# Issuing the edge-feature stores from ScalarE's queue instead of SyncE's in a fused four-layer graph network

## The diff under test

The two stores of a block's edge features are issued by ScalarE, each right behind the four evictions of its half, after a wait for these evictions. SyncE no longer issues them for blocks 0 to 23. The last block's two stores stay with SyncE, at their old place. Sizes, buffers, semaphores and the waits on them elsewhere are the same.

```diff
@@ sp_shadow
                     sp.dma_start(ids_out[d].rearrange("k (j e) -> (k j) e", e=SLOTS), idrow[d % 2])\
                         .then_inc(sem(f"ids_stored{d % 2}"), 16)
-                    if d < NT - 1:
-                        sp_e1(sp, d)
                 if step >= 2:
                     sp_segments(sp, step - 2)
...
-            sp_e1(sp, NT - 1)
+            sp_e1_last(sp)
...
-        def sp_e1(sp, d):
-
+        def sp_e1_last(sp):
+
+            d = NT - 1
             for half, (a, b) in enumerate(((0, 16), (16, SB))):
-                sp.wait_ge(sem("e1_made"), 8 * d + ((4, 8) if d < NT - 1 else (4, 7))[half])
+                sp.wait_ge(sem("e1_made"), 8 * d + (4, 7)[half])
                 sp.dma_start(e1_out[d][:, a * HID:b * HID], e1_buf[:, a * HID:b * HID])\
                     .then_inc(sem(f"e1_stored{half}"), 16)
...
@@ act_e1_half
                 n = len(e1_slots(half, r))
                 A(to[:, r:r + 4 * n - 3:4, :], bank(r, n * HID).rearrange("p (j h) -> p j h", h=HID), ACT.Copy)\
                     .then_inc(sem("e1_made"), 1)
+            act.wait_ge(sem("e1_made"), 8 * d + 4 * half + 4)
+            at = slice(16 * half * HID, (16, SB)[half] * HID)
+            act.dma_start(e1_out[d][:, at], e1_buf[:, at]).then_inc(sem(f"e1_stored{half}"), 16)
```

## The program it belongs to

```python
edge_index = jnp.stack([src, dst])
x = _layernorm(x + _L0_gnn_ref(x, edge_index, ...))
x = _layernorm(x + _L1_gnn_ref(x, edge_index, edge_attr_32, ...))
...
def _L1_gnn_ref(x, edge_index, edge_attr, W1, b1, W2, b2, W3, b3, W4, b4):
    row, col = (edge_index[0], edge_index[1])
    h = jnp.concatenate([x[row], edge_attr], axis=1)
    h = jax.nn.relu(h @ W1 + b1)
    h = h @ W2 + b2
    agg = scatter_mean(h, col, x.shape[0])
    ...
```

## Baseline

| what | before |
|---|---|
| median of 3 runs | 2091.39 us |
| profiled execution, its own time | 2095.73 us |
| its span in the trace | 2094.4 us |
| busy: PE / DVE / ACT | 1366.7 / 1133.6 / 601.6 us |
| stretch 650 to 1033 us: PE / DVE / ACT busy | 285.15 / 249.63 / 222.26 us of 383 |
| granted TensorE clock there, as a share of full | 0.73 |
| DMA share there | 0.69, at 262 GB/s |

### One profiled run, no edit

How to read it: one execution, slowest core, us unless ns; L and a number is a source line. 1 busy time by engine, 2 the same in 40 slices (tenths; PEclk the granted TensorE clock), 3 DMA queues, 4 the chain that set the end, 5 groups by cost and what they waited for, 6 DMA issues and landing times.

```text
span 2094.4 us, 49695 instructions
## 1 busy us (share of the span) xinstructions
PE 1366.7 (65%) x20608; PEld 1258.3 (60%) x20609; DVE 1133.6 (54%) x3435; ACT 601.6 (29%) x1403; POOL 790.0 (38%) x881
## 2 busy tenths in 40 slices
PE   5103200011004777777899899999799999889997
PEld 5101200010003566666689799999789999789896
DVE  8104101110003666666544756655588888888987
ACT  0000000000003565555421344444356666500000
POOL 2771777777770000000000144444000011189886
PEclk9999555555555776677799899999899999899999
DMA  7301300001013766767475578888466664244443
GB/s 223 117 14 41 106 15 15 15 14 45 14 32 142 280 266 246 269 266 266 190 285 215 199 283 313 301 313 297 170 249 236 221 250 136 99 151 169 156 175 98
DMA packets 89288, 360.78 MB, mean 172 GB/s; under 512 B 24941, under 2 KB 38432, under 8 KB 82080
## 3 DMA queue, kind: packets, MB, share of 16 engines
q1 hardware_dynamic: 75744, 349.84, 45.1%
q0 software_dynamic: 13312, 7.69, 1.6%
HBM read 250.77 MB, written 106.68 MB: 171 GB/s over the span
## 4 chain that ended last, share of the span: by engine, by line
PE 47%; another core or an unknown queue 17%; issue 13%; DVE 12%; ACT 8%; POOL 2%; DMA 1%; SPq 0%; DVEq 0%; ACTq 0%; POOLq 0%
PE ps L2573 9%; PE ps L2921 7%; PE ps L2909 5%; PE ps L3540 5%; PE ps L3187 4%; PE ps L2463 3%; ACT arena L2530 2%; PE ps L3554 2%; PE ps L700 1%; PE ps L2389 1%; DVE arena L3605 1%; ACT arena L2475 1%; PE ps L2399 1%; DVE arena L3130 1%
## 5 line engine op out<-in xcount | busy, mean ns | idle before, releaser
L2194 POOL DMA_INDIRECT recs<-arena x416 | 415.1, 998 | 203.1 <-issue 126.6
L2979 POOL CAST arena<-arena 128x512 f32<-128x512 bf16 (+1 forms) x175 | 119.2, 683 | 733.2 <-DMA arena<-hot_out 563.7
L3540 PE MATMUL ps<-arena 125*128 125x64 bf16 x5850 | 192.5, 194 | 13.2 <-issue 13.1
L3540 PEld LDWEIGHTS ps<-arena 125*128 125x128 bf16 x5850 | 186.8, 99 | 14.4 <-issue 14.0
L2463 PE MATMUL ps<-wz,arena 32*128 32x128 f32 x1248 | 83.0, 381 | 164.6 <-ACT arena L2475 89.4
L2921 PE MATMUL ps<-arena 128*128 128x125 f32 x1300 | 182.2, 282 | 0.0
L3065 DVE TENSOR_TENSOR arena<-ps,arena 128x512 f32<-128x512 f32 (+1 forms) x175 | 114.3, 653 | 118.6 <-PE ps L2909 115.6
L2463 PEld LDWEIGHTS ps<-wz,arena 32*128 32x128 f32 x1248 | 68.9, 271 | 172.6 <-ACT arena L2475 90.9
L2921 PEld LDWEIGHTS ps<-arena 128*128 128x128 f32 x1300 | 158.8, 192 | 0.0
L2369 DVE TENSOR_SCALAR arena<-iota,arena 128x128 bf16<-128x128 bf16 x650 | 127.3, 253 | 50.7 <-issue 50.7
L3012 ACT ACTIVATE arena<-arena 128x512 f32<-128x512 f32 (+1 forms) x175 | 105.1, 601 | 171.7 <-DVE arena L3065 171.7
(11 more groups left out here) (381 smaller groups left out, 2692.3 us busy)
## 6 DMA issues: line engine op xcount, KB each, us to landing
arena<-ids_out SPq DMA_DIRECT2D x100, 832.0 KB, 6.4
arena<-hot_out SPq DMA_DIRECT2D x75, 832.0 KB, 6.3
arena<-e_out SPq DMA_DIRECT2D x25, 1664.0 KB, 7.0
arena<-adj_out SPq DMA_DIRECT2D x41, 800.0 KB, 6.2
e_out<-arena SPq DMA_DIRECT2D x25, 1024.0 KB
hot_out<-arena SPq DMA_DIRECT2D x25, 832.0 KB, 6.1
adj_out<-arena SPq DMA_DIRECT2D x25, 800.0 KB, 4.4
e_out<-arena SPq DMA_DIRECT2D x25, 640.0 KB, 3.2
```

Of the source, the lines that this page charges most:

```text
L2194: nc.gpsimd.indirect_dma_start(out=recs, out_offset=bass.IndirectOffsetOnAxis(ap=slot_row[:, t:t + 1], axis=0), in_=rec_in[:, t, :], in_of ...
L2979: nc.gpsimd.tensor_copy(hot_e[s % NH][:, 0:len(js), :], hot_in[d % 2][:, js[0]:js[0] + len(js), :])\
L3540: ins = M(bank(step % 4, C, k * C), hot_r[d % 2][r][0:NP_, j * SLOTS:(j + 1) * SLOTS], px3[:, block_of(d, j), piece, r * C:(r + 1) * C], s ...
```

## Measured

Change in run time: +1.0%.

The kernel with the change takes 2111.73 us (median of 4 runs, 2110.23 to 2119.01) against 2091.11 us for the kernel before in the same job (4 runs). The ratio is 1.0102, with a 95% interval of 1.0077 to 1.0127: slower by about 21 us. The profiled execution has a span of 2108.4 us, against 2094.4 us before.

A forecast was written before the change was run, and what follows sets the result against it. It took the loop to be bound by a ping-pong of TensorE and ScalarE. No gain from SyncE, first issue absorbed, second issue 0.5 us a step, 12.5 us over 24 steps: 2104 us, range 2092 to 2122.

The forecast's parts named there:

- TensorE and ScalarE take turns: Steps from 650 to 1033 us: products, last evictions, then packing of the next block's attributes form the chain of waits.
- the stores off the path: In the steps, ScalarE's evictions of features waited 46 times for TensorE's products and not for a store.
- a freer SyncE: SyncE loses two issues of 0.32 us a step and the hold on what stands behind them; no gain counted.
- the earlier load of the next block: Load on SyncE goes some microseconds earlier; VectorE waits for it, TensorE waited for no VectorE result, so nothing is shortened.
- The first issue: On ScalarE, falls into the pause before the second half, about 2 us each over 46 evictions; absorbed.
- the second issue: On ScalarE between last eviction and packing, on the chain: 0.5 us a step, 12.5 us over 24 steps.
- the drain: On ScalarE before the packing, evictions that now overlap their follower: estimated at 0.2 us a step.
- the way to a faster kernel: TensorE's clock: fast products in 18 more steps give 22 us back against 12.5 lost, 2082 us; faster by over 0.2%: 0.08.
- a queue that pushes back: At the stores' issue, a step costs more, as when SyncE was held 1.74 us; sets the upper end.

The follow-up runs named there:

- the wait alone: Kernel before, both stores on SyncE, plus ScalarE's wait for its four evictions of the second half, no issue: 2089.26 us, ratio 0.9990.
- doubling the delay: Kernel before, both stores on SyncE, plus ScalarE's wait for its second-half evictions and two needless copies of 128 x 448: 2117.7 us, ratio 1.0119.

## Afterwards

### Why the prediction was right in sign and mechanism, and short in size

**The cause of the 21 us.** ScalarE's issue of the second half's store stands between its last eviction and the packing of the next block's attributes, on the path that every step of the loop follows. With the second store alone put on ScalarE the kernel took 2113.8 us, 1.0122 times the kernel before; with the first alone it took 2087.52 us, 0.9993 times. With both on ScalarE and only the second issued behind the packing it took 2087.75 us, 0.9988 times. And with no store moved, but ScalarE held at this place 0.66 us a step by a wait and a needless copy, the ratio was 1.0109, where the change has 1.0102. So neither a second queue nor a transfer's timing is needed for the loss.

**What bounds the loop.** The prediction had TensorE and ScalarE take turns, with the stores off the path. This held: with about 0.6 us more on ScalarE at one place the loop's 23 steps became 0.89 us longer on average. In the changed kernel's trace the chain of waits runs for long stretches through SyncE, the record loads and VectorE instead; but with the delay made by a needless copy and no transfer moved, it ran through TensorE and ScalarE, and the loss was the same, so these loads do not make it.

**No gain from a freer SyncE.** It said that the earlier load of the next block shortens nothing. In the traces VectorE's wait for records fell from 95.4 to 68.2 us in the loop. The kernel with both stores on ScalarE and the second behind the packing keeps this (74.9 us) and is at 0.9988 (0.9973 to 1.0002), no gain that can be told from zero. The Trainium skill, "DMA: Bandwidth & Descriptors", section "Issuing engines are not separate DMA queues", says that transfers from different engines run on the same 16 DMA engines, and that issuing from several saves only sequencer time. The runs agree on the second point: that time, two issues a step, was saved on SyncE and was worth nothing; the rows read here do not show which engines carried the transfers.

**The first issue is absorbed.** It said so from ScalarE's pauses of about 2 us. The issue took 0.33 us inside such a pause (1.71 us in one step), and with this store alone on ScalarE there was no loss.

**The direct cost of the second issue.** The prediction summed 0.32 us for the issue and an estimated 0.2 us for the drain, 0.5 us a step. The 0.2 us came from no row. Measured: 0.60 us in a step without other work ahead of the packing, of which the wait alone makes 0.18 (1.46 against 1.28 us from the eviction to the packing) and the issue with handing out the next operation 0.42. Summed over the 23 steps of the loop it is 13.2 us, where the prediction had 12.5 us over 24, a small miss.

**The missed term.** The sum had no term for TensorE's clock; it stood only as the way to a faster kernel, in which shifted pauses give more fast batches and 22 us come back. Here it went the other way. The loop is 20.5 us longer, 13.2 us of it direct, so 7.3 us are left. In the same stretch the mean granted clock fell from 0.73 to 0.67. Of the 23 batches of the 25 aggregation products, the same work each time, seven took under 3 us before and one after; together they took 3.4 us more. The other 3.9 us lie between the packing and these products. This is most of the difference between the 2111.7 us measured and the 2104 us forecast. That the time stayed inside the range is in part luck, as its upper end had been set for another reason, a queue that pushes back; ScalarE's 48 issues took 0.33 to 0.35 us each, so none did.

**How far the clock's part is shown.** That the 7.3 us come with lower clock rows is read from the traces. No run set the clock itself, so as a cause it is argued. The delays show that this part does not grow with the length of the delay: with 0.18 us a step it gave 4.1 us back, at 0.60 to 0.66 us it took 7.3 to 8.0 us, and at 1.13 us it gave 3.9 us back, which is why doubling the delay cost next to nothing more. That it hangs on where TensorE's pauses fall is not shown. In that last kernel the mean clock of a fixed stretch, 0.68, does not tell the gain by itself, since more of the stretch is then pause; the aggregation products do, which took 80.2 us in the 23 steps against 84.8 us before.

### What to carry to other kernels

Before moving an issue onto a compute engine, look at the two operations it will stand between. Here it was free in the pause before a wait, and behind work already handed out it overlapped; between two operations on the path it cost its length plus the drain (the wait for the operations ahead to end), every step. The queue it came from was not on the path, so there was nothing to gain against that.

When TensorE's clock changes within the steps of a loop, as here, a shift of some tenths of a microsecond can move the time by more or by less than itself. Price the direct part from the rows, put a term of either sign for the clock beside it, and try more than one delay before reading a slope.

### What the runs showed of the hardware that was not expected

A wait for ScalarE's own evictions delayed the packing by 0.18 us a step and the kernel by nothing that can be told from zero (0.9990, 0.9973 to 1.0007); a delay of 1.13 us cost hardly more than one of 0.66 us (1.0119 and 1.0109).

In the kernel with the second store placed behind the packing in program order, its issue ran before the packing had started (871.47 us against 871.86 us), while ScalarE was still at the operation ahead of it.

The same 25 products took 2.71 us in one step and 4.22 us in another, where the granted clock was 0.84 and 0.50.
